# Attention scores in pairs on two 64-row tiles of TensorE, and one of four copies of transposed probabilities moved to ScalarE

**Trace summary.** How to read it: one execution, slowest core, us unless ns; L and a number is a source line. 1 busy time by engine, 2 the same in 40 slices (tenths; PEclk the granted TensorE clock), 3 DMA queues, 4 the chain that set the end, 5 groups by cost and what they waited for, 6 DMA issues and landing times.

```text
span 897.5 us, 14784 instructions
## 1 busy us (share of the span) xinstructions
PE 770.2 (86%) x4390; PEld 418.4 (47%) x4390; DVE 721.4 (80%) x1714; ACT 517.8 (58%) x2196; POOL 381.4 (42%) x279
## 2 busy tenths in 40 slices
PE   5657999999878799999877799999977879799975
PEld 2223555466423365556523355646632336455642
DVE  0799785799899876689999977679999978568872
ACT  2543575698543195499743256579854328339851
POOL 2277513543175441264166551454327544246400
PEclk9699999999999999999999899999999999899995
DMA  5221000001022100000112100000102100000000
GB/s 223 69 73 59 13 1 1 3 1 54 12 71 59 35 1 2 2 2 1 54 51 77 36 13 1 1 2 1 54 21 74 48 12 2 1 0 2 1 2 12
DMA packets 12155, 25.82 MB, mean 29 GB/s; under 512 B 1520, under 2 KB 1904, under 8 KB 11952
## 3 DMA queue, kind: packets, MB, share of 16 engines
q1 hardware_dynamic: 12080, 24.91, 8.7%
HBM read 23.73 MB, written 1.18 MB: 28 GB/s over the span
## 4 chain that ended last, share of the span: by engine, by line
PE 43%; DVE 33%; ACT 9%; issue 9%; POOL 4%; DVEq 1%; POOLq 0%; ACTq 0%
PE ps L521 11%; DVE h L1025 10%; PE ps L532 6%; DVE d_bx L1017 6%; ACT prob L810 5%; PE ps L545 5%; PE ps L616 4%; POOL hc L1285 4%; PE ps L359 3%; PE ps L642 2%; DVE prob_T L1107 2%; DVE n_max L1099 2%; PE ps L443 2%; DVE res L1231 2%; PE ps L433 1%
## 5 line engine op out<-in xcount | busy, mean ns | idle before, releaser
L810 ACT ACTIVATE prob<-ps,n_max 128x120 f32<-128x120 f32 (+1 forms) x768 | 268.9, 390 | 11.0 <-DVE n_max L1099 11.0
L1300 POOL TENSOR_TENSOR k_exp<-k_T,const_w 128x960 f32<-128x960 f32 (+1 forms) x92 | 167.0, 1838 | 170.5 <-ACT k_T L762 67.8
L1285 POOL TENSOR_TENSOR hc<-h,c_s 128x512 f32<-128x512 f32 x124 | 157.1, 1269 | 165.6 <-DVE h L1025 165.6
L521 PE MATMUL ps<-k_exp,q_T 128*128 128x480 f32 (+1 forms) x384 | 192.0, 585 | 0.7 <-DVE k_exp L1093 0.6
L810 ACT ACTIVATION_READ_ACCUMULATOR prob<-ps,n_max 128x1 f32 x768 | 179.7, 234 | 0.0
L746 ACT ACTIVATE ps<-dt,neg_a 128x508 f32<-128x508 f32 x128 | 87.7, 687 | 133.6 <-DVE h L1025 132.9
L1099 DVE TENSOR_REDUCE n_max<-ps 128x4 f32<-128x480 f32 (+1 forms) x192 | 127.6, 665 | 39.5 <-PE ps L521 36.9
L1025 DVE TENSOR_TENSOR_SCAN h<-ps,d_bx 128x512 f32<-128x512 f32 x128 | 154.1, 1211 | 0.0
L532 PEld LDWEIGHTS ps<-const_w,prob 128*120 128x120 f32 (+1 forms) x768 | 87.6, 138 | 119.4 <-ACT prob L810 82.9
L1107 DVE COPY prob_T<-ps 120x512 f32<-120x512 f32 (+1 forms) x192 | 130.6, 680 | 11.7 <-PE ps L532 7.8
L443 PE MATMUL ps<-hc,const_w 128*128 128x512 f32 x248 | 128.7, 644 | 12.9 <-POOL hc L1285 12.9
(11 more groups left out here) (148 smaller groups left out, 993.1 us busy)
## 6 DMA issues: line engine op xcount, KB each, us to landing
c_s<-c_rows SPq DMA_DIRECT2D x64, 256.0 KB, 3.2
rest_w<-rest_w_dram SPq DMA_DIRECT2D x1, 2761.0 KB, 11.4
x_pad<-x_pad_dram SPq DMA_DIRECT2D x4, 262.0 KB, 3.2
x<-x_tok_dram SPq DMA_DIRECT2D x4, 256.0 KB, 2.7
out_dram<-x SPq DMA_DIRECT2D x4, 256.0 KB, 2.0
mamba_w<-mamba_w_dram SPq DMA_DIRECT2D x1, 818.0 KB, 4.5
u<-conv_rep_dram SPq DMA_DIRECT2D x1, 512.0 KB, 5.3
ctx_T<-ctx_T_dram SPq DMA_DIRECT2D x4, 120.0 KB, 2.6
```

The lines of the kernel that those rows point to most:

```text
L521: nc.tensor.matmul(S[k % NS][:, 0:HQ * keys], q_T[:, s * LEN:(s + 1) * LEN], k_exp[s % 2][:, q * HQ:(q + 1) * HQ, 0:keys], start=True, sto ...
L810: ex = nc.scalar.activation(prob[k % NP][:, h_, 0:keys], S[k % NS][:, h_ * keys:(h_ + 1) * keys], ACT.Exp, bias=n_max[k % NP][:, h_:h_ + 1 ...
L1285: nc.gpsimd.tensor_tensor(hc[i % (2 * NM)][:, :], h[n % NM][:, j, :], c_s[n % NCS][:, :], ALU.mult).then_inc(m_hc, 1)
L1300: nc.gpsimd.tensor_tensor(*masked_k(s, half, 2, ATTN[a]["keys"]), ALU.mult).then_inc(at[a, "km"], 1)
```

**Old kernel.**

| | before |
|---|---|
| median of three | 898.24 us |
| the profiled execution | 899.63 us |
| its span | 897.5 us |
| TensorE busy | 770.2 us (86%) |
| VectorE busy | 721.4 us (80%) |
| ScalarE busy | 517.8 us (58%) |
| GpSimd busy | 381.4 us (42%) |
| the chain that ended last, by engine | TensorE 43%, VectorE 33%, ScalarE 9%, issue 9%, GpSimd 4% |
| scores on TensorE (L521), share of that chain | 11% |
| mean granted clock of TensorE | 0.961 |

**Computes.**

```python
qh = (q @ Wq + bq).reshape(B, LQ, 16, 8).transpose(0, 2, 1, 3)
kh = (k @ Wk + bk).reshape(B, LKV, 16, 8).transpose(0, 2, 1, 3)
vh = (v @ Wv + bv).reshape(B, LKV, 16, 8).transpose(0, 2, 1, 3)
attn = softmax(einsum('bhqd,bhkd->bhqk', qh, kh) * scale, axis=-1)
out = einsum('bhqk,bhkd->bqhd', attn, vh).reshape(B, LQ, 128)
x = layernorm(x + out @ Wo + bo)
```

**Change tried.** The mask is now periodic: every half of the 128 rows (64 rows, 8 heads) has its own pattern over 8 slots, so `k_exp` holds 8 copies of the keys instead of 16, and slot t carries head t in the upper rows and head 8+t in the lower. A score matmul uses 64 rows of it and of `q_T`, in the upper or the lower half of the array, and the order of quads becomes 0, 2, 1, 3, so that two neighbouring steps use the two halves. Scores are issued in pairs, on four banks of PSUM instead of three. The fourth bank is freed by putting the product, the turned reciprocals and the projection into one bank. The mask of a sequence is one GpSimd operation of 8 copies instead of two. The copy of the third transposed quad of each sequence is made by ScalarE, behind the exponentials of the fourth. Two semaphores of the layernorm are replaced by ordering with one shared semaphore.

```diff
-NS, NP, NT = 3, 4, 2
+NS, NP, NT = 4, 4, 2
+QUAD_OF, ACT_COPY = (0, 2, 1, 3), 2
...
-        k_exp = [sb(f"k_exp{i}", [128, HEADS, LEN]) for i in range(2)]
+        k_exp = [sb(f"k_exp{i}", [128, 2 * HQ, LEN]) for i in range(2)]
...
-        S = [ps[:, i, :] for i in (4, 5, 0)]
+        S = [ps[:, i, :] for i in (4, 5, 0, 3)]
...
-        O = [ps[:, 2, :], ps[:, 3, :]]
-        O_PV, O_R, O_PROJ = ([o[:, i * 128:(i + 1) * 128] for o in O] for i in (0, 1, 3))
+        O = [ps[:, 2, i * 128:(i + 1) * 128] for i in range(4)]
+        O_PV, O_R, O_PROJ = O[0:2], O[2], O[3]
...
+        def after_copy(eng, chain, g, k):
+
+            a, i, r = chain[k // STEPS], k % STEPS // QUADS, k % QUADS
+            if r == ACT_COPY:
+                eng.wait_ge(at[a, "pa"], g * SG + i + 1)
+            else:
+                eng.wait_ge(at[a, "pt"], (g * SG + i) * (QUADS - 1) + r + (r < ACT_COPY))
...
                 def scores(k):
...
+                    if i == 0 and a == "s1":
+                        pe.wait_ge(at[a, "km0"], g * PAIR + r // PAIR + 1)
+                    elif r == 0:
+                        pe.wait_ge(at[a, "km"], km_count(chain, g, i))
+                    top, masked = 64 * (QUAD_OF[r] // 2), slice(r // PAIR * HQ, (r // PAIR + 1) * HQ)
                     if k >= NS:
                         after_step(pe, chain, g, "e", k - NS)
...
-                    nc.tensor.matmul(S[k % NS][:, 0:HQ * keys], q_T[:, s * LEN:(s + 1) * LEN],
-                                     k_exp[s % 2][:, q * HQ:(q + 1) * HQ, 0:keys],
-                                     start=True, stop=True).then_inc(at[a, "s"], 1)
+                    nc.tensor.matmul(S[k % NS][:, 0:HQ * keys], q_T[top:top + 64, s * LEN:(s + 1) * LEN],
+                                     k_exp[s % 2][top:top + 64, masked, 0:keys], start=True, stop=True,
+                                     tile_position=(top, 0)).then_inc(at[a, "s"], 1)
...
-                    if k + NS - 1 < steps:
-                        scores(k + NS - 1)
+                    if k % PAIR == 0 and k + PAIR < steps:
+                        for ahead in range(PAIR):
+                            scores(k + PAIR + ahead)
...
+                def copy_turned(k):
+                    a = chain[k // STEPS]
+                    keys = ATTN[a]["keys"]
+                    after_step(act, chain, g, "t", k)
+                    if k >= QUADS:
+                        after_seq(act, chain, g, "o", k // QUADS - 1)
+                    nc.scalar.copy(prob_T[k % QUADS][0:keys, :, :], tiles(PTS[k % NT])[0:keys, :, :]).then_inc(at[a, "pa"], 1)
...
                     if k < steps:
                         exps(k)
+                    if k % QUADS == ACT_COPY + 1 and k < steps:
+                        copy_turned(k - 1)
...
-                    if 0 < k <= steps:
+                        of = residual_stats(done)
+                    if 0 < k <= steps and (k - 1) % QUADS != ACT_COPY:
                         copy_prob_T(k - 1)
...
-                    for half in range(int(i == 0 and a == "s1"), 2):
-                        nc.gpsimd.tensor_tensor(*masked_k(s, half, 2, ATTN[a]["keys"]), ALU.mult).then_inc(at[a, "km"], 1)
+                    nc.gpsimd.tensor_tensor(*masked_k(s, 0, 1, ATTN[a]["keys"]), ALU.mult).then_inc(at[a, "km"], 1)
```

More of the change, by code:

```diff
@@ L50 @@
     ffn_w1=(128, FFN_TILES * 128), ffn_b1=(128, FFN_TILES), ffn_w2=(128, FFN_TILES * 128), ffn_b2=(1, DM))
-CONST_W = dict(ident=(128, 128), head_mask=(128, HEADS), rank=(128, EXPERTS), ones=(128, 128))
+CONST_W = dict(ident=(128, 128), head_mask=(128, 2 * HQ), rank=(128, EXPERTS), ones=(128, 128))
 def columns(blob):
@@ L76 @@
 STEPS = SG * QUADS
-FRONT_LINKS, DVE_LINKS = 18, 102
+FRONT_LINKS, DVE_LINKS = 18, 126
 def build(nc, x_tok_d, x_pad_d, ctx_d, mamba_d, conv_d, rest_d, const_d, sel_d, out_d):
@@ L210, in masked_k @@
         def masked_k(s, part, parts, keys):
-            shape, heads = [128, HEADS // parts, keys], slice(part * HEADS // parts, (part + 1) * HEADS // parts)
+            shape, heads = [128, 2 * HQ // parts, keys], slice(part * 2 * HQ // parts, (part + 1) * 2 * HQ // parts)
             return (k_exp[s % 2][:, heads, 0:keys], k_T[:, s, 0:keys].unsqueeze(1).to_broadcast(shape),
@@ L237, in build @@
         for a in ATTN:
-            for n in ("qkv", "q", "k", "v", "km0", "km", "s", "m", "e", "t", "pt", "o", "rt", "rp", "rT", "oT", "op", "r", "st", "mv"):
+            for n in ("qkv", "q", "k", "v", "km", "s", "m", "e", "t", "pt", "pa", "o", "rt", "rp", "rT", "oT", "op", "r"):
                 at[a, n] = sem(f"{a}_{n}")
+        at["s1", "km0"] = sem("s1_km0")
         at["x0", "xb"], at["s1", "xb"] = sem("x0_xb"), sem("s1_xb")
@@ L287, in to_project, with km_count @@
             return i + SG if i is not None and i + SG < SG * len(chain) else None
-        def km_count(chain, g, i, half):
-            first = int(i < SG and chain[0] != "x0")
-            return g * (2 * SG - first) + 2 * (i % SG) + half + 1 - first
+        def km_count(chain, g, i):
+            first = int(i < SG and chain[0] == "s1")
+            return g * (SG - first) + i % SG + 1 - first
         def pair_count(g, p):
@@ L507, in scores @@
                 def scores(k):
-                    i, q = divmod(k, QUADS)
+                    i, r = divmod(k, QUADS)
                     a, s = chain[i // SG], i % SG
                     keys = ATTN[a]["keys"]
-                    if q == 0:
+                    if r == 0:
                         after_seq(pe, chain, g, "q", i)
[L513 to L516, removed]
+                    if i == 0 and a == "s1":
[3 more added lines that the diff above has]
+                    top, masked = 64 * (QUAD_OF[r] // 2), slice(r // PAIR * HQ, (r // PAIR + 1) * HQ)
                     if k >= NS:
                         after_step(pe, chain, g, "e", k - NS)
-                    elif k >= 1 and following is not None and chain != ["x0"]:
+                    elif 1 <= k <= HALVES and following is not None and chain != ["x0"]:
                         pe.wait_ge(m_abs, following * 2 + k)
-                    nc.tensor.matmul(S[k % NS][:, 0:HQ * keys], q_T[:, s * LEN:(s + 1) * LEN],
-                                     k_exp[s % 2][:, q * HQ:(q + 1) * HQ, 0:keys],
-                                     start=True, stop=True).then_inc(at[a, "s"], 1)
+                    nc.tensor.matmul(S[k % NS][:, 0:HQ * keys], q_T[top:top + 64, s * LEN:(s + 1) * LEN],
+                                     k_exp[s % 2][top:top + 64, masked, 0:keys], start=True, stop=True,
+                                     tile_position=(top, 0)).then_inc(at[a, "s"], 1)
                 def transposes(k):
@@ L529, in transposes @@
                     if k >= NT:
-                        after_step(pe, chain, g, "pt", k - NT)
+                        after_copy(pe, chain, g, k - NT)
                     for h_ in range(HQ):
@@ L538, in values @@
                     keys = ATTN[a]["keys"]
-                    after_step(pe, chain, g, "pt", i * QUADS + QUADS - 1)
+                    after_copy(pe, chain, g, i * QUADS + ACT_COPY)
+                    after_copy(pe, chain, g, i * QUADS + QUADS - 1)
                     after_seq(pe, chain, g, "v", i)
                     if i >= 2:
-                        after_seq(pe, chain, g, "r", i - 2)
+                        after_seq(pe, chain, g, "oT", i - 2)
                     for h_ in range(HQ):
@@ L545, in values @@
                             mm = nc.tensor.matmul(O_PV[i % 2][32 * q:32 * q + 32, :], v_head[0:keys, s, q, h_, :],
-                                                  prob_T[q][0:keys, h_, :], start=(h_ == 0), stop=(h_ == HQ - 1),
+                                                  prob_T[QUAD_OF.index(q)][0:keys, h_, :], start=(h_ == 0), stop=(h_ == HQ - 1),
                                                   tile_position=(0, 32 * q))
@@ L551, in transpose_r @@
                     after_seq(pe, chain, g, "rt", i)
-                    nc.tensor.transpose(O_R[i % 2], r_tok[i % 2][:, :, :].rearrange("p h d -> p (h d)"),
+                    if i >= 1:
+                        after_seq(pe, chain, g, "rT", i - 1)
+                    nc.tensor.transpose(O_R, r_tok[i % 2][:, :, :].rearrange("p h d -> p (h d)"),
                                         ident).then_inc(at[chain[i // SG], "rp"], 1)
@@ L557, in out_proj @@
                     after_seq(pe, chain, g, "oT", i)
-                    nc.tensor.matmul(O_PROJ[i % 2], o_T[i % 2][:, :], W(f"{a}_wo"),
+                    if i >= 1:
+                        after_seq(pe, chain, g, "r", i - 1)
+                    nc.tensor.matmul(O_PROJ, o_T[i % 2][:, :], W(f"{a}_wo"),
                                      start=True, stop=True).then_inc(at[a, "op"], 1)
@@ L578, in attention @@
                     keep_clock(IDLE, 1, TOK // 2)
-                for k in range(NS - 1):
+                for k in range(PAIR):
                     scores(k)
@@ L802, in exps @@
```

(41 more changed lines are left out.)

**Estimate beforehand.** ScalarE was to take over from TensorE as the limit, saving 0.1 us on 24 sequences and 0.4 us on the other 24, some 12 us, plus 1 or 2 us at the starts of s1: 885 us, between 873 and 897.

**Effect.** Slower: a run takes 1.5% more time than it did.

| | before | changed |
|---|---|---|
| median | 898.16 us (4 runs) | 913.51 us (4 runs) |
| ratio, 95% interval | 1 | 1.0154 (1.0123 to 1.0185) |
| the profiled execution | 899.63 us | 912.48 us |
| its span | 897.5 us | 910.7 us |
| TensorE / VectorE / ScalarE / GpSimd busy | 770.2 / 721.4 / 517.8 / 381.4 us | 731.7 / 692.5 / 539.2 / 295.2 us |

The account below looks back on a forecast made before the run.

Parts of the forecast that it names:

- TensorE sets the pace, and the scores are half of its chain: In the attentions: a chain of waits in s1 and x1 holding only TensorE, half of it scores, 7.8 us a sequence.
- Each pair runs together and takes 1.6 us, or with half overlap 0.8 us, off TensorE, so that its floor is 6.2 to 7.0 us a sequence: Score matmuls: 0.81 us of chain each, two pairs a sequence run together; up to 1.6 us off TensorE.
- the low case, half overlap: Score pairs in the attentions: if only half overlaps, TensorE is relieved of 0.8 us a sequence.
- ScalarE, with the copy, is busy 7.7 us, 7.4 in x0, so a sequence takes that: Attentions: ScalarE's 7.15 us a sequence plus a copy of some 0.55 us makes it the limit; last group about 7.4 us.
- VectorE loses a 0.68 us copy: Attentions: VectorE gives up one 0.68 us copy a sequence, from about 7.3 us to 6.6 us.
- 1 or 2 us gained at the starts of s1, from the single mask operation: Starts of s1: the second half of the mask no longer waits for GpSimd, 1 or 2 us.
- The other side: Attentions: ScalarE waits at each copy or TensorE's clock is lower; 0.2 us more a sequence, 908 us; slower given 0.10.

**Why the prediction was wrong.**

**The outcome and its cause.** The forecast was 885 us (873 to 897), faster; measured 913.51 us, 1.54% slower. The main cause: ScalarE's copy of the third transposed quad stands in the cycle of waits that sets a sequence's time and lengthens it, and the overlapping scores, which were to pay for it, gave nothing back, since what it takes to make them overlap cost as much as the overlap brought. In numbers, with all copies on VectorE: scores one at a time on 128 rows, with all the other changes in, took 901.27 us (ratio to the kernel before 0.9992); issued in pairs 924.12 us, 23 us more; in the 64-row form without overlap 940.45 us, 16 us more; with overlap 912.58 us, 28 us less. At full clock that last kernel's attentions are as long as before (28.30 us for x0 and 59.43 us for s1 and x1 in a group, against 27.91 and 59.66). ScalarE's copy then lengthens them to 29.06 and 61.06 us, 2.4 us a group and 9.6 us in all, most of the 13.2 us by which the span grew. The times alone don't show this: without the copy the kernel took 912.58 us, hardly less, as it ran with a lower clock (mean 0.935 against 0.956). Where the clock was no lower without the copy, its cost shows in the times too: added to the kernel with single scores on 128 rows it made 901.27 us into 914.84 (mean clock 0.953 and 0.960).

**TensorE sets the pace, and the scores are half of its chain.** Right for the kernel before, as far as it goes: in the stretch read, its chain was TensorE alone, and with the scores one at a time in the 64-row form, which only lengthens TensorE's work, the kernel took 933.65 us with a chain that was again TensorE alone. But a second path, through ScalarE, was as long. With single scores on 128 rows TensorE was busy without a gap and a sequence took 7.80 to 7.86 us; the copy on ScalarE alone, 0.48 us in the chain, made that 8.27 to 8.34 us. So relief of TensorE could pay only as far as it shortened that path too, and it hardly did.

**Each pair runs together and takes 1.6 us, or with half overlap 0.8 us, off TensorE, so that its floor is 6.2 to 7.0 us a sequence.** The size held: between two products with V TensorE was busy 7.86 us before and 6.74 us after in x0, 7.79 and 6.98 us in the run s1 and x1. The reason given for the low case, half overlap, did not. With all copies on VectorE, TensorE was busy 7.85 and 7.80 us with single scores on 128 rows, 8.00 and 7.93 us in pairs, 8.28 and 8.26 us in the 64-row form on one half, and 6.69 and 6.97 us on two halves. So the overlap took 1.6 and 1.3 us off; the form put back 0.3 us and the pairwise order 0.13 to 0.15 us. The 0.3 us is the price of changes between 64-row and 128-row matmuls, which the prediction put at nothing. With one score at a time the 64-row form took 933.65 us where the 128-row form took 901.27. The rows for it were in the trace of the kernel before, in its chain of waits from 200 to 212 us:

```profile
206.61 0.22 PE ps L502 x2
206.84 0.41 PE ps L433 x2
207.25 0.22 PE ps L434 x2
207.47 1.00 PE ps L521 x2
...
208.90 0.81 PE ps L521 x2
```

L433 and L434, the projections to keys and values, contract over 64 rows. The first of them takes 0.19 us more than the second, and the score (L521) behind them 0.19 us more than the next one.

**ScalarE, with the copy, is busy 7.7 us, 7.4 in x0, so a sequence takes that.** This is the step that failed. ScalarE was busy 7.71 us a sequence in the run s1 and x1, as forecast, and 6.98 us in x0, 0.4 us less than forecast; the copy added 0.47 to 0.48 us to it where 0.55 was estimated. But a sequence took 8.02 us, and 8.19 in x0. ScalarE's instructions stand in a fixed order, and in x0 it waits twice a sequence: 0.65 us for the turned reciprocals and 0.53 us for the projections. Both depend on work that starts only when its own exponentials are done: transposition, product, VectorE's copy and scaling, output projection, projection, back to ScalarE. Those waits are part of a cycle through three engines. They were in the trace of the kernel before, 0.64 and 0.67 us in x0 and 0.53 us in the run s1 and x1, and the lighter TensorE shortened them by only 0.13 us and 0.25 us, less than the 0.48 us that the copy added. The forecast took the largest busy sum for the period, which puts these waits at nothing. The copy stands in this cycle, ahead of the exponentials of the next sequence's first step, for which the transposition ahead of the product waits. With the 128-row scores one at a time it cost 0.47 to 0.48 us a sequence in the middle of a stage, less at its end, and 13.6 us in all; a second copy in the changed kernel cost 0.49 to 0.50 us a sequence and about 22 us.

**VectorE loses a 0.68 us copy.** True (721.4 to 692.5 us busy, 0.6 us a sequence), and worth nothing: the limit was not VectorE's sum. With single scores on 128 rows, moving the copy from VectorE to ScalarE cost 13.6 us.

**The order of the pairs.** The prediction did not consider it, and so put it at nothing. TensorE's order had a score in the step in which it waits for the scaled output. With pairs in even steps that step has none, and two scores stand elsewhere: 23 us on 128 rows.

**1 or 2 us gained at the starts of s1, from the single mask operation.** Not seen. From the last exponential of x0 to the first of s1 it is 41.6 us in both kernels in three groups (40.1 us in the last), and with single scores on 128 rows and the new mask the run s1 and x1 took 59.74 us in the first group, against 59.67 before.

**The other side.** The way named there, ScalarE waiting for maxima or transposes at the copy, or TensorE at a lower clock in the attentions, 0.2 us a sequence and 908 us, is near what came in its number: 0.23 us in s1 and x1, 0.33 us in x0. Its mechanisms are not what came, so the number is near by luck. ScalarE did not wait at any of its 48 copies, it waited for maxima no longer than before (10.6 against 11.0 us in the whole kernel), and the clock was full in all attentions. The clock outside them can have had up to 2.6 us: that is what the changed kernel took more there, with the mean granted clock at 0.956 instead of 0.961.

**Still open.** Why the kernel without ScalarE's copy is granted less clock (0.931 to 0.935 in four runs, against 0.950 to 0.956) was not settled. Its attentions are 4.0 us shorter in all, where 9.6 us would have been at full clock, and its span is the same because the rest is 4.4 us longer; from 235 to 240 us its clock was 0.51 where the changed kernel had 1.00. Whether pairs placed elsewhere, and still whole, would pay was not shown either.

**What to carry to other kernels.**

Before giving work to the engine with idle time, ask what ends that idle time. If it is a cycle that runs through the engine itself, an instruction put between its last wait and the result that others wait for can lengthen the period by its full time: here 0.47 to 0.50 us for a copy of 0.48 us with single scores or as a second copy, and 0.25 to 0.27 us for the one copy of the changed kernel. An engine's busy sum is not its period: add the waits that come back to its own work. When matmuls use part of the array, count the changes of form per unit of work, and price them from a place in the trace where the same matmul stands behind each form. When matmuls are regrouped so that they overlap, look at which wait they filled where they stood.

**What the runs showed of the hardware.**

- Two FP32 score matmuls over 64 rows each, on the two halves, take the time of one: four instructions in 1.00 us behind a 128-row transposition, a change of form included, where one score takes 1.00 us, and two on one half 1.80 us.
- A change of row count costs 0.19 us before a score or a projection (0.81 to 1.00 us, 0.22 to 0.41 us), as the chain of waits divides the time. Scores one at a time in the 64-row form made the kernel 32 us longer than on 128 rows (933.65 against 901.27 us).
- Less work can mean less clock: with about 118 us of its span at the lower level, 1.2 GHz (an estimate from the mean of 0.935: 2 x 0.065 x 911 us), the kernel with all copies on VectorE and shorter attentions ended no earlier than the changed one with about 80 us (2 x 0.044 x 911 us). Only the coincidence is shown, not what triggers it.
